# The second RMS norm of a vision tower, applied after the projections instead of before them

### Which function is being tuned?

```python
h = _L0_tok_ref(x, ...)                      # 16 x 37 x 256
x = _layernorm(h)
x = x + global_latent_attn(rmsnorm(x, norm1_w), g_wq, ...)
x = x + local_gqa_attn(rmsnorm(x, norm2_w), l_wq, l_wk, l_wv, l_wo)
h = h + x

def rmsnorm(x, w):
    return x * rsqrt(mean(x * x) + 1e-6) * w

def local_gqa_attn(x, wq, wk, wv, wo):
    q, k, v = x @ wq, x @ wk, x @ wv         # 16 heads of 16 for q, 4 for k and v
    q, k = rope(q), rope(k)
    q = q * rsqrt(mean(q * q) + 1e-6)        # per head; k in the same way
    return softmax(q k^T / 4, causal) v @ wo # the window of 64 is longer than 37 tokens
```

### What does the change do?

The normalised stream of the second layer is no longer formed. The weights of the norm are multiplied into the three projection matrices once, early, on GpSimd. The projections then read the stream `x0` itself. The scale 1/r of a token cancels in queries and keys, which are normalised per head, if their epsilon is multiplied by r squared: that term is made by ScalarE and VectorE in two parts (a rounded one and the rest) and added to the per-head mean square by one more matmul. For the values the scale is brought from a row onto the partitions by 32 single-column matmuls, and VectorE multiplies it in where ScalarE copied before. The two `weight_peak` calls now stand between the two halves of the residual sum, `w1` in the first layer and `w2` in the second.

```diff
+STREAM_BUSY = 2
...
+        er = ah[0:64].rearrange("p h t -> p (h t)")
+        both_parts = al[0:64, 0, 0:P]
...
+            def weight_folded(weight):
+
+                pool.wait_ge(s_attn_w[1], 48)
+                for w in (wq_sb[1], lk_sb, lv_sb):
+                    for c in range(C):
+                        ins = nc.gpsimd.tensor_scalar(w[:, c, :], w[:, c, :], weight[:, c:c + 1], 0.0, ALU.mult, ALU.add)
+                    ins.then_inc(s_fold, 1)
...
+            def stream_squares(hf):
+
+                act_e.wait_ge(s_x0, hf + 1)
+                squares(1, hf, x0)
+
+            def epsilon_scaled(hf):
+
+                act_e.wait_ge(s_var, 2 + hf + 1)
+                nc.scalar.activation(et[:, half(hf)], ps[2 + hf][:, 0:HALF], ACT.Identity,
+                                     bias=eps[:, 3:4], scale=RMS_EPS)
+                nc.scalar.activation(er[:, half(hf)], ps[2 + hf][0:64, 0:HALF], ACT.Identity,
+                                     bias=eps[0:64, 3:4], scale=RMS_EPS).then_inc(s_et, 1)
...
+                    if a == 1 and u == 1:
+                        epsilon_scaled(0)
+                        stream_squares(1)
+                    if a == 1 and u == 3:
+                        epsilon_scaled(1)
...
-                        nc.scalar.activation(rs[:, (u - 1) % 2, :], ps[(u - 1) % 2][:, 0:HALF],
-                                             ACT.Abs_reciprocal_sqrt, bias=eps[:, 2:3]).then_inc(s_qars, 1)
...
+                        else:
+                            nc.scalar.activation(rs[:, (u - 1) % 2, :], ps[(u - 1) % 2][:, 0:HALF],
+                                                 ACT.Abs_reciprocal_sqrt).then_inc(s_qars, 1)
...
+                    if a == 1 and u == NPROJ - 1:
+                        act_e.wait_ge(s_rv, 1)
+                        nc.scalar.activation(rv[:], ps[3][:, 0:B], ACT.Abs_reciprocal_sqrt, scale=1.0 / RMS_EPS)\
+                            .then_inc(s_rvt, 1)
...
-            for a in range(2):
-                if a == 1:
-                    norm(1, mean=False, eps_at=2)
-                qk_units(a)
-                load_table(ACT.Exp)
-                act_e.wait_ge(s_vz, 1)
-                values_copied(a, 0)
-                attention(a)
+            qk_units(0)
+            load_table(ACT.Exp)
+            act_e.wait_ge(s_vz, 1)
+            values_copied(0)
+            attention(0)
+            load_table(ACT.Abs_reciprocal_sqrt)
+            stream_squares(0)
+            qk_units(1)
+            load_table(ACT.Exp)
+            attention(1)
...
-                        link(nc.vector.scalar_tensor_tensor(t, t, eps[:, 2:3], rs2[:, k, :], ALU.add, ALU.mult))
+                        if a == 0:
+                            link(nc.vector.scalar_tensor_tensor(t, t, eps[:, 2:3], rs2[:, k, :], ALU.add, ALU.mult))
+                        else:
+                            link(nc.vector.tensor_tensor(t, t, rs2[:, k, :], ALU.mult))
...
+            def epsilon_parts(hf):
+
+                dve.wait_ge(s_et, hf + 1)
+                nc.vector.tensor_tensor(er[32:64, half(hf)], et[32:64, half(hf)], er[32:64, half(hf)].bitcast(f32),
+                                        ALU.subtract).then_inc(s_er, 1)
+
+            def values_scaled(j):
+
+                if j == 0:
+                    dve.wait_ge(s_rvt, 1)
+                    link(nc.vector.scalar_tensor_tensor(rw[:], ps[3][:, 0:B], 1.0 / RMS_EPS, rv[:], ALU.mult, ALU.mult))
+                    link(nc.vector.scalar_tensor_tensor(rw[:], rw[:], -0.5, rv[:], ALU.mult, ALU.mult))
+                    link(nc.vector.scalar_tensor_tensor(rw[:], rw[:], 1.5, rv[:], ALU.add, ALU.mult))
+                dve.wait_ge(s_vps, 2 + j + 1)
+                for g in range(2):
+                    rows = slice(64 * g, 64 * g + S)
+                    ins = nc.vector.tensor_tensor(
+                        v4[rows, HB * j:HB * (j + 1), :, g, :],
+                        ps[2 + j][rows, :].rearrange("p (i h d) -> p i h d", i=HB, h=KVH),
+                        bc(rw[rows, HB * j:HB * (j + 1)].unsqueeze(2).unsqueeze(3), [S, HB, KVH, HD]), ALU.mult)
+                ins.then_inc(s_v, 1)
...
             for a in range(2):
+                qk_units(a)
                 if a == 1:
-                    norm_apply(1, 4, 2)
-                qk_units(a)
+                    values_scaled(0)
                 for p in range(PAIRS):
                     normalise_grouped(a, p)
-                if a == 0:
-                    dve.wait_ge(s_ffw, 32)
-                    weight_peak(0, w1_sb)
+                    if a == 1 and p == 1:
+                        values_scaled(1)
+                dve.wait_ge(s_ffw, 32)
                 for hf in range(2):
+                    if hf == 1:
+                        weight_peak(a, (w1_sb, w2_sb)[a])
...
-                if a == 0:
-                    weight_peak(1, w2_sb)
...
+            def mean_square(n, hf):
+
+                pe.wait_ge(s_sq, 2 * n + hf + 1)
+                for c in range(C):
+                    ins = mm(ps[2 + hf][:, 0:HALF], const("mean"), sq[:, c, half(hf)], c == 0, c == C - 1)
+                ins.then_inc(s_var, 1)
...
-                                ins = mm(bank, w, xn[:, c, half(hf)], c == 0, c == C - 1)
+                                ins = mm(bank, w, (xn, x0)[a][:, c, half(hf)], c == 0, c == C - 1)
                         ins.then_inc(s_proj, 1)
+                        if a == 1 and u in (0, 2):
+                            mean_square(1, u // 2)
                     if u >= 1:
                         pe.wait_ge(s_qsq, n)
                         if u >= 3:
                             pe.wait_ge(s_qk, n - 2)
-                        mm(ps[(u - 1) % 2][:, 0:HALF], const("headmean"), sq2[:, (u - 1) % 2, :], True, True)\
-                            .then_inc(s_qms, 1)
+                        ins = mm(ps[(u - 1) % 2][:, 0:HALF], const("headmean"), sq2[:, (u - 1) % 2, :], True, a == 0)
+                        if a == 1:
+                            hf = QK_UNITS[u - 1][1]
+                            pe.wait_ge(s_er, hf + 1)
+                            ins = mm(ps[(u - 1) % 2][:, 0:HALF], both_parts, er[:, half(hf)], False, True)
+                        ins.then_inc(s_qms, 1)
                     if u < NPROJ:
 
                         pe.wait_ge(s_qcp, n + 1)
+                        if a == 1 and u == 0:
+                            pe.wait_ge(s_x0, 2)
                         mm(ps[4 + 2 * (u % 2) + 1][:, 0:HALF], const("swap"), qcopy[:, u % 2, :], True, True)\
                             .then_inc(s_swap, 1)
+                    if a == 1 and u == 4:
+                        value_scales()
+
+            def value_scales():
+
+                pe.wait_ge(s_et, 2)
+                for i in range(B):
+                    for g in range(2):
+                        ins = mm(ps[3][64 * g:64 * g + 64, i:i + 1], et[0:1, i * S:i * S + 64], const("ones", 1)[:, 0:1],
+                                 True, True)
+                ins.then_inc(s_rv, 1)
...
+                if a == 1 and j == 1:
+                    pe.wait_ge(s_v, 3)
...
-                                ins = mm(out_, xn[:, c, at:at + 64], lv_sb[:, c, :], c == 0, c == C - 1)
+                                ins = mm(out_, x0[:, c, at:at + 64], lv_sb[:, c, :], c == 0, c == C - 1)
...
-                    norm(1, mean=False)
-                    pe.wait_ge(s_attn_w[1], 48)
+                    keep_busy(0, STREAM_BUSY)
+                    pe.wait_ge(s_fold, 3)
+                    pe.wait_ge(s_sel, 2)
```

More of the change, by code:

```diff
@@ L120, in program @@
         sq = sb("sq", [P, C, T])
-        x0 = sb("x0", [P, C, T])
+        x0 = sb("x0", [P, C, TP])
         xn = sb("xn", [P, C, TP])
@@ L124, in program @@
         ars0 = sb("ars0", [P, T])
-        var = sb("var", [P, T])
+        var = sb("var", [P, TP])
+        et = var
+        rv = sb("rv", [P, B])
+        rw = sb("rw", [P, B])
         nt = sb("nt", [P, T])
@@ L244, in program @@
         s_xn = sem("normalised_ready")
+        s_fold = sem("second_norm_weight_in_the_weights")
+        s_et = sem("epsilon_over_square_scale_ready")
+        s_er = sem("epsilon_parts_ready")
+        s_sel = sem("part_adder_ready")
+        s_rv = sem("value_scales_summed")
+        s_rvt = sem("value_scales_table_rsqrt")
         s_x0s = sem("attention_stream_normalised")
@@ L415, in _ @@
             nc.gpsimd.memset(eps[:, 2:3], RMS_EPS).then_inc(s_init, 1)
+            nc.gpsimd.memset(eps[:, 3:4], RMS_EPS * RMS_EPS).then_inc(s_init, 1)
+            nc.gpsimd.memset(et[:, T:TP], 1.0).then_inc(s_init, 1)
+            nc.gpsimd.memset(x0[:, :, T:TP], 0.0).then_inc(s_init, 1)
             nc.gpsimd.memset(xn[:, :, T:TP], 0.0).then_inc(s_init, 1)
@@ L419, in _, with norm_weighted @@
             nc.gpsimd.memset(e[:, :, EC:], 1.0).then_inc(s_init, 1)
-            def norm_weighted(n, weight):
-                src = x0 if n == 1 else xc
+            def norm_weighted(weight):
```

(88 more changed lines are left out.)

### What does the profiler show before the change?

How to read it: one execution, slowest core, us unless ns; L and a number is a source line. 1 busy time by engine, 2 the same in 40 slices (tenths; PEclk the granted TensorE clock), 3 DMA queues, 4 the chain that set the end, 5 groups by cost and what they waited for, 6 DMA issues and landing times.

```text
span 382.1 us, 9079 instructions
## 1 busy us (share of the span) xinstructions
PE 356.5 (93%) x3540; PEld 296.5 (78%) x3540; DVE 232.7 (61%) x494; ACT 183.6 (48%) x377; POOL 142.2 (37%) x154
## 2 busy tenths in 40 slices
PE   8999999899889899999999999999999999999674
PEld 6654666577658799999999999999997756776343
DVE  0265689786879345555555555555553539746686
ACT  0156943486474244444444444444436476444161
POOL 0035852360350255665666544453310025500012
PEclk9999999999998989999999999999999999999699
DMA  8940000000550314444544454544200000000001
GB/s 291 362 141 2 3 6 29 0 3 3 174 160 2 112 60 143 148 146 146 146 146 146 144 143 133 144 137 136 71 1 2 0 2 2 3 3 0 2 1 63
DMA packets 14862, 32.03 MB, mean 84 GB/s; under 512 B 2480, under 2 KB 4464, under 8 KB 14576
## 3 DMA queue, kind: packets, MB, share of 16 engines
q1 hardware_dynamic: 12592, 29.66, 24.7%
q10 hardware_dynamic: 2240, 1.95, 1.5%
HBM read 30.91 MB, written 0.69 MB: 83 GB/s over the span
## 4 chain that ended last, share of the span: by engine, by line
PE 72%; DVE 13%; ACT 6%; DMA 5%; issue 3%; ACTq 1%; SPq 0%; DVEq 0%
PE psum L1128 71%; DMA region<-in_w_lin 2%; DMA km<-in_experts 2%; DVE xn L827 1%; DVE nt L821 1%; DVE nt L823 1%; DVE nt L824 1%; DMA wb<-weights 1%; DVE rc L892 1%; DVE km L1110 1%; ACT sq L584 1%; PE psum L1295 1%; ACT L572 1%; ACT region L784 1%; ACT km L606 1%
## 5 line engine op out<-in xcount | busy, mean ns | idle before, releaser
L1128 PE MATMUL psum<-xh,split_all 128*128 128x296 f32 x544 | 124.2, 302 | 1.9 <-DVE rt L1024 1.9
L478 POOL TENSOR_TENSOR split_all<-km,split_all 128x768 fp32r<-128x768 f32 x34 | 63.6, 1875 | 85.9 <-ACT split_all L706 85.9
L1128 PEld LDWEIGHTS psum<-xh,split_all 128*128 128x128 f32 x544 | 93.0, 191 | 2.3 <-DVE rt L1024 2.1
L1128 PE MATMUL psum<-xl,split_all 128*128 128x296 f32 (+1 forms) x288 | 85.8, 302 | 0.2 <-ACT e L679 0.2
L726 ACT ACTIVATE ah<-rt 128x296 fp32r<-128x296 f32 x68 | 30.8, 453 | 78.3 <-DVE rt L1024 71.9
L1128 PEld LDWEIGHTS psum<-xl,split_all 128*128 128x128 f32 (+1 forms) x288 | 53.9, 189 | 1.9 <-issue 1.3
L1026 DVE TENSOR_TENSOR al<-rt,ah 128x296 fp32r<-128x296 f32 x64 | 30.0, 469 | 33.2 <-ACT ah L726 33.2
L1021 DVE TENSOR_TENSOR rb<-psum,wb 128x296 f32<-128x296 f32 x64 | 29.9, 467 | 32.9 <-ACT psum L724 29.2
L1128 PE MATMUL psum<-ah,split_all 128*128 128x296 f32 x272 | 48.7, 301 | 0.4 <-ACT ah L726 0.4
L1128 PEld LDWEIGHTS psum<-ah,split_all 128*128 128x128 f32 x272 | 40.9, 189 | 0.6 <-ACT ah L726 0.6
L1024 DVE TENSOR_TENSOR rt<-rb,psum 128x296 f32<-128x296 f32 x64 | 29.7, 463 | 5.2
(11 more groups left out here) (174 smaller groups left out, 540.2 us busy)
## 6 DMA issues: line engine op xcount, KB each, us to landing
km<-in_experts SPq DMA_DIRECT2D x34, 384.0 KB, 4.0
wb<-weights SPq DMA_DIRECT2D x32, 296.0 KB, 3.7
w_sb<-in_w SPq DMA_DIRECT2D x2, 1024.0 KB, 11.6
region<-in_x SPq DMA_DIRECT2D x6, 296.0 KB, 5.4
region<-in_w_lin ACTq DMA_DIRECT2D x6, 128.0 KB, 6.5
qkv_sb<-in_qkv_w SPq DMA_DIRECT2D x1, 768.0 KB, 4.8
cst<-in_consts ACTq DMA_DIRECT2D x1, 502.5 KB, 6.9
out<-x SPq DMA_DIRECT2D x2, 148.0 KB, 1.8
```

The source lines that it names most:

```text
L478: nc.gpsimd.tensor_tensor(wl[i], ring[i], wh[i].bitcast(f32), ALU.subtract)\
L1128: return nc.tensor.matmul(out_, lhsT, rhs, start=start, stop=stop, skip_group_check=True)
```

### What were the times without the change?

| what | before |
|---|---|
| median of 3 runs | 383.69 us (383.24 to 385.24) |
| the profiled execution's own time | 384.19 us |
| span of the profiled execution | 382.1 us |
| busy: TensorE (PE), its weight loads (PEld) | 356.5 us (93%), 296.5 us (78%) |
| busy: VectorE (DVE), ScalarE (ACT), GpSimd (POOL) | 232.7 us (61%), 183.6 us (48%), 142.2 us (37%) |
| granted TensorE clock, mean | 0.98 |

### What was expected?

It took TensorE to pace the query and key units and VectorE's reciprocals the attention. Terms: 383.7 + 1.5 (end of attention) + 1.2 (w2 peak) = about 386.3 us, 80% between 383.0 and 388.3.

### Did it help?

Slower: a run takes 0.93% more time than it did.

The changed kernel is slower, by 0.9%. Its median is 387.32 us (383.2 to 388.79, 13 runs) against 383.24 us (381.58 to 385.4, 13 runs) for the kernel before; the ratio is 1.0093, 95% interval 1.0059 to 1.0127, so about 3.6 us. A ratio here is taken over the fast executions of both kernels and is not the quotient of the medians.

A forecast was written before the change was run, and what follows sets the result against it.

The forecast's parts named there:

- The mean squares: Between the second layer's query and key units on TensorE: the mean of the squares moves there, 2.26 us for both halves.
- single-column sums: On TensorE, before the value sums: 32 sums bringing the scale onto the partitions, at most 2.08 us.
- epsilon sum: In the second attention's query and key units: six small sums on TensorE, an estimated 0.2 us each.
- first scaling: VectorE, before the second half's value sums, which wait for it: three small steps and two products, about 1.9 us.
- second scaling: VectorE, in the second attention's run of reciprocals: about 1.3 us, part of it hidden by idle there.
- the reciprocals pace the attention: Second attention: VectorE's run of reciprocals sets its pace, so the second scaling stands in the way; about 1.3 us, partly hidden.

### Why the prediction came out as it did

The forecast was 386.3 us, 2.6 us above the 383.69 us known then (its terms add up to 386.4 us); measured were 387.32 us, 4.1 us above the median beside it, or 3.6 us by the ratio. Direction and range held, the size was too small. Two losses of TensorE's clock, told below, stand in the trace and in no term of the sum, so that the number came within about 1 us is in part luck.

- **The first projection of the second layer starts earlier, by 5.5 us, as the chain of the norm ahead of it goes.** Right: it started at 62.43 us in place of 68.52 us. That part of this lasts was shown by a kernel that leaves the scaling of the values out and has the w2 peak in its old place: 381.52 us against 383.57 us for the kernel before.
- **The sums that move between the query and key units leave 0 to 1.5 us of it when the values are summed.** Wrong: the value sums started 0.3 us later than before (83.23 against 82.89 us). The mean squares and the 2.1 us of single-column sums were sized well; an epsilon sum took 0.33 us and not 0.2, an estimate with no row beside it. The term that was missing is TensorE's clock: behind the 32 single-column sums it fell to 0.62, and the projection and head means there took 3.49 us in place of 1.82. With two sums in place of 32 the clock stayed at 1.00 there and the value sums followed the first projection by 17.41 us in place of 20.80.
- **VectorE's scaling of the values brings the first reciprocal of the attention about 1 us later and its end 1.5 us later.** The mechanism was right, the sizes were short: 1.9 and 2.2 us. TensorE's wait for the first scaling was 1.49 us; the rest of the 1.9 us is the lead that was already lost, 0.3 us behind in place of up to 1.5 us ahead. Of the second scaling's 1.38 us only 0.3 us stayed, as VectorE's idle between the reciprocals hid the rest. That the reciprocals pace the attention holds for the changed kernel, where the chain of waits runs over them from 91.01 to 101.34 us; in the kernel before it runs over TensorE there (12.71 us from 81.69 us).
- **The w2 peak, moved between the halves of the residual sum, lengthens the path by 1 to 1.4 us.** The wait was right: the centring came 2.0 us later relative to the attention, the squares on ScalarE 1.2 us. Missing again was the clock: behind a TensorE wait of 2.49 us it fell to 0.50, and the mean sums took 3.45 us in place of 2.26. With 14 matmuls whose result nobody reads in that wait they took 2.40 us and the kernel 385.80 us, a ratio of 1.0043 in place of 1.0093. With the peak in its old place the ratio was 1.0053.

The main cause of the slowdown is the scaling of the values: without it the kernel took 383.43 us, a ratio of 0.9985 (0.9955 to 1.0016) to the kernel before in place of 1.0093 (1.0059 to 1.0127). By the traces it costs in three ways: 2.1 us of single-column sums on the engine that paces the layer, some 1.7 us by the lower clock behind them, and a TensorE wait of 1.5 us for VectorE. The times don't separate these three: with two sums in place of 32 the ratio was 1.0039 (1.0011 to 1.0066), which overlaps the changed kernel's interval. The w2 peak between the halves of the residual sum comes second; its old place and the filled wait each gave 0.4 to 0.5%, with intervals that overlap the changed kernel's, so its share is shown by the traces better than by the times. How much of each saving reaches the end is not settled: but for the trace with the filled wait, the clock falls again in the router or first expert sums, at another place and for another length in each.

By the Trainium skill, TensorE: Matmul & The Clock Gate, "What's actually happening", the array's clock is set by how busy the engine has been of late. The fall behind TensorE's wait agrees with that: 0.50 behind the wait of 2.49 us, 1.00 with the wait filled. Behind the single-column sums the profile shows TensorE busy throughout, and the clock fell all the same, to 0.62.

By the Trainium skill, TensorE: Matmul & The Clock Gate, "Wait — 56ns, not 53.3ns?", matmuls don't start less than some 25 ns apart however few columns they move. The single-column sums keep to that: 64 passes of one column took 2.14 us, 33 ns each, as long as the 64 passes of 64 columns of the value sums (2.08 us).

### What carries over to other kernels?

Moving a scale past a matmul shortens the chain ahead of it, but the scale has to be paid somewhere: look whether the engine that receives it paces the stage, and whether someone waits for it. A sum of one column cost TensorE as much here as one of 64 (2.14 and 2.08 us for 64 passes); a row might better be brought onto the partitions on an engine with time to spare, or where TensorE waits anyway, which no run here tried. Price new waits and matmuls of one column twice: once for their length, and once for what the next matmuls take if the clock falls.

### What was not expected of the hardware?

- The granted clock fell behind single-column matmuls though the profile shows TensorE without a gap: from 76 to 79 us it was busy for 3.00 of 3.00 us, and the clock in the next 3 us was 0.62. All three profiled kernels with the 32 sums show the fall there (0.62, 0.69 and 0.63 from 79 to 82 us); the kernel before and the three without the 32 sums, one of which keeps two of them and the whole scaling, show 1.00.
- The scatter between runs of one kernel goes with the clock: of 13 runs of the changed kernel the three with a mean clock of 0.991 took 383.2 to 385.5 us, and the four with 0.973 or less took 388.32 to 388.79 us. At 0.991 the kernel before took 381.23 to 384.3 us in 15 runs taken beside the experiments, 1.7 us less on average than those three, so the clock is not the whole loss.
- With one wait of 2.5 us filled by 14 matmuls the clock stayed at 1.00 for the 12 us that followed as well, through the router and first expert sums, where every other trace here lost it for 2 us or more. That is one profiled execution, and that the filling is the reason so far behind it is not shown.
